# Order of the columns in the one-step LSTM stage: time and then batch, in place of batch and then time

### Which function is being tuned?

```python
# x (64, 128, 128) is (b, t, d); adj (128, 128)
h = relu(einsum('ts,bsh->bth', adj, x @ Wg0 + bg0))
h = relu(einsum('ts,bsh->bth', adj, h @ Wg1 + bg1))
for p in 1..4:                       # windows of p steps along t
    nw = T // p
    wins = h[:, :nw * p, :].reshape(B * nw, p, H)
    last = lstm_last(Wih[p-1], Whh[p-1], bih[p-1], bhh[p-1], wins)   # zero initial state
    h[:, arange(nw) * p + p - 1, :] = last.reshape(B, nw, H)
x = layernorm(x + h)
x = layernorm(x + second_gnn(x, adj, W1, b1, g1, be1, W2, b2, g2, be2))
```

### What does the change do?

The relu of the second layer writes its 512 columns as (t, b) in place of (b, t), and so does the low half beside it. The gates, the cell and the state keep whatever order the columns have. The two writes into `H_hi` and `H_lo` then read the state in the order in which it lies.

```diff
+        def by_batch(buf):
+
+            return buf[:, :].rearrange("p (t b) -> p b t", b=NB)
...
-                    nc.scalar.activation(h2_hi[c % SLOTS][:, :], h2_bank[:, :], ACT.Relu).then_inc(h2_hi_out, 1)
+                    nc.scalar.activation(by_batch(h2_hi[c % SLOTS]), h2_bank[:, :].rearrange("p (b t) -> p b t", b=NB),
+                                         ACT.Relu).then_inc(h2_hi_out, 1)
...
-                    nc.vector.scalar_tensor_tensor(out=h2_lo[k][:, :], in0=h2_bank[:, :], scalar=0.0, in1=h2_hi[k][:, :].bitcast(F32),
+                    nc.vector.scalar_tensor_tensor(out=by_batch(h2_lo[k]), in0=h2_bank[:, :].rearrange("p (b t) -> p b t", b=NB),
+                                                   scalar=0.0, in1=by_batch(h2_hi[k]).bitcast(F32),
                                                    op0=ALU.max, op1=ALU.subtract).then_inc(h2_lo_out, 1)
...
-                    by_time = p1_state[:, :].rearrange("p (b t) -> p t b", b=NB)
+                    by_time = p1_state[:, :].rearrange("p (t b) -> p t b", b=NB)
```

### What did one profiled run look like?

The page is one execution under the profiler, slowest core; times in us unless marked ns, Lnnn a source line. Parts: engine busy times, 40 slices in busy tenths (PEclk is TensorE's granted clock), DMA queues, the critical chain, the costliest instruction groups (busy, mean ns, idle before and its releaser), DMA issues.

```text
span 446.6 us, 6108 instructions
## 1 busy us (share of the span) xinstructions
PE 427.6 (96%) x2048; PEld 329.7 (74%) x2048; DVE 351.1 (79%) x789; ACT 308.7 (69%) x569; POOL 84.9 (19%) x159
## 2 busy tenths in 40 slices
PE   8899999997999999999999999999979999998994
PEld 7788888876878889999997888778746654444672
DVE  3369998898897779697877666999969995885885
ACT  3476667767768667675858555557789995881676
POOL 8000000000000000000000000228657730003783
PEclk9999999999999999999999999999999999999998
DMA  6411011200000000000000000011013200000355
GB/s 209 141 47 48 29 45 48 70 1 0 0 2 1 0 1 0 1 1 1 0 0 2 0 1 1 0 47 44 7 48 94 75 22 0 0 1 0 96 142 141
DMA packets 27144, 15.28 MB, mean 34 GB/s; under 512 B 1155, under 2 KB 26666, under 8 KB 27114
## 3 DMA queue, kind: packets, MB, share of 16 engines
q1 hardware_dynamic: 26306, 13.05, 10.1%
q0 software_dynamic: 736, 1.84, 1.2%
q10 hardware_dynamic: 72, 0.02, 0.0%
HBM read 10.70 MB, written 4.19 MB: 33 GB/s over the span
## 4 chain that ended last, share of the span: by engine, by line
PE 72%; ACT 13%; DVE 12%; issue 2%; POOL 0%; ACTq 0%; DVEq 0%; POOLq 0%
PE bank L578 8%; PE bank L580 8%; PE bank L579 8%; PE bank L901 6%; PE bank L590 5%; PE bank L592 5%; PE bank L591 5%; ACT hid L954 4%; PE bank L914 4%; ACT x L778 3%; PE bank L373 3%; PE bank L379 3%; PE bank L368 3%; PE bank L912 3%; PE bank L362 3%
## 5 line engine op out<-in xcount | busy, mean ns | idle before, releaser
L631 ACT ACTIVATE gate<-bank,gate_bias 128x512 f32<-128x512 f32 (+1 forms) x182 | 114.5, 668 | 50.5 <-PE bank L592 50.4
L822 POOL TENSOR_TENSOR h_sum<-H_hi,H_lo 128x512 f32<-128x512 f32 x16 | 21.5, 1348 | 280.3 <-DVE H_lo L693 273.0
L578 PE MATMUL bank<-H_hi,w_hi 128*128 128x512 f32 (+1 forms) x182 | 70.9, 390 | 2.9 <-ACT p_gate L420 1.3
L580 PE MATMUL bank<-H_hi,w_lo 128*128 128x512 f32 (+1 forms) x182 | 70.5, 387 | 0.0
L579 PE MATMUL bank<-H_lo,w_hi 128*128 128x512 f32 (+1 forms) x182 | 70.5, 387 | 0.0
L661 DVE TENSOR_TENSOR cell_in<-gate,gate 128x512 f32<-128x512 f32 (+1 forms) x32 | 21.5, 671 | 35.9 <-ACT gate L631 35.9
L590 PE MATMUL bank<-state_hi,w_hi 128*128 128x512 f32 (+1 forms) x128 | 49.0, 383 | 0.3 <-DVE state_lo L693 0.3
L592 PE MATMUL bank<-state_hi,w_lo 128*128 128x512 f32 (+1 forms) x128 | 48.8, 381 | 0.0
L591 PE MATMUL bank<-state_lo,w_hi 128*128 128x512 f32 (+1 forms) x128 | 48.7, 381 | 0.0
L637 ACT ACTIVATE cell_tanh<-cell 128x512 f32<-128x512 f32 (+1 forms) x50 | 30.5, 610 | 19.9 <-DVE cell L671 18.1
L578 PEld LDWEIGHTS bank<-H_hi,w_hi 128*128 128x128 f32 x182 | 34.2, 188 | 10.7 <-ACT p_gate L420 1.7
(11 more groups left out here) (142 smaller groups left out, 875.9 us busy)
## 6 DMA issues: line engine op xcount, KB each, us to landing
xs<-in_x_dram SPq DMA_DIRECT2D x16, 256.0 KB, 2.7
xr<-in_x_dram SPq DMA_DIRECT2D x16, 256.0 KB, 2.7
out_dram<-normed SPq DMA_DIRECT2D x16, 256.0 KB, 2.3
w_nat<-in_L_gnn_Wih_dram POOLq DMA_DIRECT2D x3, 256.0 KB, 5.1
w_nat<-in_L_gnn_Whh_dram POOLq DMA_DIRECT2D x3, 256.0 KB, 5.2
w_nat<-in_L_gnn_Wih_dram SPq DMA_DIRECT2D x1, 256.0 KB, 3.4
w_nat<-in_L_gnn_W_dram POOLq DMA_DIRECT2D x2, 128.0 KB, 3.1
wg<-in_L_gnn_Wg_dram SPq DMA_DIRECT2D x2, 64.0 KB
```

The lines of the kernel that those rows point to most:

```text
L578: nc.tensor.matmul(ps, w_hi[p - 1][0][:, g, :], in_hi, start=True, stop=False)
L580: last = nc.tensor.matmul(ps, w_lo[p - 1][0][:, g, :], in_hi, start=False, stop=step == 0)
L631: nc.scalar.activation(gate[x][g][:, 0:n], gate_bank_of(x, g)[:, 0:n], FUNCS[g], bias=gate_bias[:, j:j + 1]).then_inc(gates_out[x], 1)
```

### What were the times without the change?

| what | value |
|---|---|
| time, median of 3 runs | 447.95 us (447.81 to 449.2) |
| the profiled execution | 448.55 us, span 446.6 us |
| PE, DVE, ACT busy in the span | 427.6, 351.1, 308.7 us |
| granted clock of TensorE | 0.997 |
| `h2_hi` L425, ACT, x16 | mean 610 ns |
| `h2_lo` L505, DVE, x16 | mean 681 ns |
| cast into `H_hi` L514, DVE, x16 | mean 725 ns |
| `p1_cell`, `pre1`, `z2`, `p1_state` (L489, L494, L499, L510), DVE, x16 each | mean 684, 692, 680, 691 ns |
| the three gates L420, ACT, in one go | 1.84 us |
| `p1_cell_tanh` L432, ACT, x16 | mean 620 ns |
| last gates of p = 1 begin (L420) | 108.27 us |

### What was predicted before the run?

The prediction took TensorE to bound most of the changed stage, with VectorE and ScalarE exposed in the last three iterations. Gains of 0.33 + 0.7 = 1.0 us gave 447.95 - 1.0 = 446.9 us, range 445.8 to 448.3.

### Faster or slower?

The kernel needs nearly the same time, 0.24% more.

| | before | changed |
|---|---|---|
| time, median | 448.66 us (22 runs, 447.54 to 449.37) | 449.56 us (22 runs, 448.73 to 450.88) |
| ratio changed / before | | 1.0024, 95% interval 1.0016 to 1.0031 |
| span of the profiled execution | 446.6 us | 447.5 us |
| relu of layer 2 into `h2_hi`, ScalarE | 610 ns | 1101 ns |
| its low half `h2_lo`, VectorE | 681 ns | 1088 ns |

The kernel became slower by 0.0024 x 448.66 = 1.08 us, with an interval from 0.7 to 1.4 us; the two medians differ by 0.90. The median of before over 22 runs is 0.7 us above that of the first three, so the prediction's 1.0 us gain would have stood at 447.7 on this base, and the upper end of its range at 449.0.

What follows compares the result with a forecast made beforehand.

Steps and rivals of the forecast that it cites:

- the prediction's 1.0 us gain: Last three p = 1 iterations, after TensorE runs out of chunks: 0.33 + 0.7 = 1.0 us less waiting by ScalarE.
- the price of the new stride: Second layer's relu (ScalarE) and low half (VectorE), writing words 16 bytes apart: taken as free, staying near 0.61 and 0.68 us.
- Its rival: Tail's first two iterations: strided relu about 1.0, low half 1.1 us; 2 x (0.4 + 0.4) less 1.0 gives 448.5; slower: 0.08.
- within 0.3%: Whole kernel: time changes by at most 0.3% either way, chance 0.62; faster by more 0.30, slower 0.08.
- the two writes into H: Cast and subtraction on VectorE, source made contiguous: about 0.45 and 0.75 us from 0.72 and 1.08, some 0.6 less per chunk.
- 0.33, 0 and 0.7 us: Gains in the last three p = 1 cycles: late VectorE 0.33, ScalarE-bound cycle nothing, subtraction into H some 0.7.
- ScalarE's own work: Second of the last three cycles, 100.40 to 104.27 us: 1.84 + 0.61 + 0.63 us on ScalarE leaves nothing to gain.
- TensorE's hold on the middle: Most of the changed stage: only matmuls in the chain, 5.62 us per chunk, so relieving VectorE gains nothing until near 93 us.

### Why was the prediction wrong?

**The cause of the slower kernel.** The two instructions that now do the reordering, the relu on ScalarE (0.61 to 1.10 us) and its low half on VectorE (0.68 to 1.09 us), write single words 16 bytes apart in SBUF, and the low half reads one of its sources so too. They stand one behind the other in the cycles of the last chunks of p = 1, where TensorE has nothing left to hide them. Call this the tail: from the last `pre1` that TensorE released to the last gates of p = 1. Put in one at a time beside the contiguous reads for H, the strided relu lengthened the tail by 0.85 us and the strided low half by 0.97 us, and the low half cost 0.37 us more at the head of the stage. Against the 1.09 us that the cheaper writes into H gave back, this makes +1.10 us, and the kernel became 1.08 us slower (ratio 1.0024, 1.0016 to 1.0031). With the same reordering done by reading PSUM with the stride and writing contiguously, the two instructions took 0.61 and 0.68 us and the kernel was faster than before, by a ratio of 0.9977 (0.9965 to 0.9989).

**The step that failed** is the price of the new stride: "so I take a stride alone to be free and leave both near 0.61 and 0.68 us". Both took 1.1 us. The step was taken from one row of the kernel before, the cast into `H_hi`, which read SBUF with 512 bytes from word to word and ran at 0.725 us. But that row was not at its full rate either: the same cast took 0.42 us in the later LSTM stages, where its source was contiguous. And the subtraction beside it, with that same strided source and a second one, took 1.08 us where 0.69 is usual; that row was evidence for a price of about 0.4 us, and the prediction used it, as the gain. A price that goes away on one side when a stride is removed had to be expected on the side where a stride is added. The prediction knew that no row had the new pattern. Its rival, 0.4 us more for each of the two instructions in each of two cycles, was what happened in the tail, and its 448.5 us belonged inside the range, which ended at 448.3.

**The forecast's size and its chances.** The forecast was a ratio of 0.998, and the measured 1.0024 lies about as far on the other side of 1. The band "within 0.3%", to which the prediction gave 0.62, holds both, so that it came in is luck: the mechanism in it did not.

**The gain was right, if not in every term.** The prediction expected 0.45 and 0.75 us for the two writes into H; they took 0.43 and 0.69. It expected 1.0 us less in the tail; with the reads for H alone changed the tail was 1.09 us shorter and the ratio 0.9978 (0.9967 to 0.9990). Split over the last three cycles it expected 0.33, 0 and 0.7 us, and measured were 0.41, 0.17 and 0.51. In the second cycle ScalarE's own work was not the whole of it: the tanh began 0.68 us after the relu before and 0.48 us after it in that run, where the cell was ready earlier. The good total is in part two misses that cancel.

**TensorE's hold on the middle was right.** The prediction had TensorE alone set the pace until it runs out of chunks. The period of a chunk stayed at 5.63 us (5.62 before) although ScalarE had 0.49 us more to do in each, and from the fill to the last `pre1` both kernels took 73.15 us. Over 16 chunks the two instructions took 14.4 us more, (1101 - 610 + 1088 - 681) ns x 16, and only the 2.2 us of them at head and tail counted.

**What was left out** is the fill of the pipeline. At the head, TensorE's second-layer matmul waits until the low half of the chunk before has left the bank (2.03 us from `pre1` to the matmul before, 2.40 after). The prediction looked only at the tail, and its price for the rival, 448.5 us or +0.55, missed this 0.37 us. On the tail alone it had 2 x 0.8 - 1.0 = +0.6, and +0.75 was measured; 0.20 us more was lost ahead of the three last cycles, where the low half delayed the state (`pre1` to gates 2.90 us in place of 2.70).

**The Trainium skill** has a rule that bears on the step that failed. On the page "Vector Engine (DVE) Microarchitecture Reference", section "Measured stream behaviour on trn2", it says that a port of VectorE streams at its full rate only where 4-byte words come in adjacent pairs, and that hopping with every word costs about 0.65 of a cycle or more per element, which at the 0.96 GHz of that section is an estimate of 0.68 ns or more. This case's trace agrees: the low half became 0.407 us dearer over 512 columns, 0.8 ns per column, with one source and the destination hopping. The page gives no figure for strided access by ScalarE; here ScalarE paid 0.491 us over 512 columns, 0.96 ns per column, for single words, and 0.046 us for pairs of words.

### What carries over to other kernels?

When a reordering is moved from one instruction to another, try it in the strided read of PSUM by the instruction that empties the bank, which was free here on ScalarE and VectorE alike. Single float32 words 16 bytes apart in SBUF added 0.4 to 0.5 us to a 128 x 512 instruction, and on ScalarE a write in pairs of words added 0.05 us. If a row shows that removing a stride gives 0.4 us, charge the same for a stride that is added, on every engine, until a row says otherwise. And in a stage bound by one engine, walk the fill as well as the drain: what the other engines do is hidden in the middle and exposed at both ends, and two dearer instructions one behind the other in a dependency cycle are both paid in each of its turns.

### What did the runs show of the hardware that was not expected?

- A relu on ScalarE, 128 x 512 float32 out of PSUM: 610 ns written contiguously, 656 ns in pairs of words, 1101 to 1107 ns in single words 16 bytes apart. In all three the bank is read in order; with the bank read at 512 bytes from word to word and a contiguous write it took 610 ns.
- The same on VectorE with a subtraction of an SBUF operand: 681 ns with contiguous SBUF accesses, whether PSUM was read in order or at 512 bytes, and 1088 ns with the SBUF operand and the output at 16 bytes. Which of the two SBUF accesses costs how much was not tried.
- The cast from SBUF to SBUF took 427 ns with a contiguous source and 725 ns with one at 512 bytes, although its destination was scattered in runs of four words both times. The subtraction beside it, with the same source and a second one in runs of four words, took 693 and 1076 ns.
